# Rebuilding the input stage of a state-space scan: own banks, straight-line code, another home for its loads

### What is the reference?

```python
xz = xs @ in_proj_w.T
xc, z = jnp.split(xz, 2, axis=-1)
xp = jnp.pad(xc, ((K - 1, 0), (0, 0)))
xc = silu(sum((xp[k:k + n] * conv_w[:, k] for k in range(K))) + conv_b)
dbc = xc @ x_proj_w.T
dt = softplus(dbc[:, :DT_RANK] @ dt_proj_w.T + dt_proj_b)
Bm = dbc[:, DT_RANK:DT_RANK + D_STATE]
Cm = dbc[:, DT_RANK + D_STATE:]
# scan: h = exp(dt*A)*h + dt*xc*Bm ;  y = (h @ Cm + xc*D) * silu(z)
```

### What does the change do?

In the input stage the x and z halves get banks of their own, the step's bias becomes a row of its product (a row of ones in `dbc`), and the 32 rows to be split are brought by four transfers onto 128 partitions. Row buffer and outputs are doubled, the loop becomes straight-line code, and SyncE issues the loads of rows. The weights that can be are loaded during the phase before. In the scan, the weights of the next phase are issued after the first chunk's loads, and the loads and inputs of a fifteenth chunk are left out.

```diff
+def mamba_weights(sp, A, M, sem):
+    sp.dma_start(M.inw[:, :, :], A["in_wT"].rearrange("(c p) f -> p c f", p=P)).then_inc(sem, 16)
+    ...
@@ spread_scores, sync
             sp.dma_start(v[:, :, :], A["v_d"].rearrange("(p c) h -> p c h", p=P)).then_inc(vl, 16)
+            mamba_weights(sp, A, M, ml)
             sp.wait_ge(out_r, 1)
@@ mamba_in, sync
-            store_szq(0)
-            with sp.Fori(1, NCH) as i:
-                c.wait(prt_r)
-                store_parts(i - 1)
-                c.wait(dtu_r)
-                store_steps(i - 1)
-                store_szq(i)
-                c.turn()
+            def load(i):
+                if i > 1:
+                    sp.wait_ge(xt_r, 2 * (i - 1))
+                sp.dma_start(xs[:, i % 2, :, :], rows(A["xs_d"], TB)[:, i * NB:(i + 1) * NB, :]).then_inc(xl[i % 2], 16)
+            def spread_rows(i):
+                sp.wait_ge(dbs_r, i + 1)
+                if i:
+                    sp.wait_ge(prt_r, i)
+                for q in range(QS):
+                    sp.dma_start(raw[q * RQ:(q + 1) * RQ, :], dbc[NR:48, q * TQ:(q + 1) * TQ]).then_inc(raw_l, 16)
+            load(0)
+            load(1)
+            ...
+            store_szq(0)
+            for i in range(1, NCH + 1):
+                if i + 1 < NCH:
+                    load(i + 1)
+                spread_rows(i - 1)
+                store_parts(i - 1)
+                store_steps(i - 1)
+                if i < NCH:
+                    store_szq(i)
@@ mamba_in, tensor
-            def body(i, first, last):
-                if not last:
-                    c.wait(xT_r)
-                    project_in(i, 0)
-                if not first:
-                    c.wait(xcs_pe)
-                    ...
-                if not last:
-                    turned(i + 1)
-                if not first:
-                    c.wait(dbs_pe)
-                    c.wait(dp_f)
-                    ...
-                if not last:
-                    project_in(i, 1)
+            for i in range(NCH + 1):
+                if i:
+                    steps_in(i - 1)
+                if i + 1 < NCH:
+                    turned(i + 1, 0)
+                if i:
+                    steps(i - 1)
+                if i + 1 < NCH:
+                    turned(i + 1, 1)
+                if i < NCH:
+                    project_z(i)
+                if i + 1 < NCH:
+                    project_x(i + 1)
@@ mamba_in, scalar
-            def turned(i):
-                c.wait(xt_r)
-                load((i + 1) % NCH)
-                ...
-                    for h in range(2):
-                        ch.mark(act.activation(ab[:, h, :], dp[:, h, 0:TC], ACT.Abs, bias=vec[:, 1, h, :]))
+            def magnitude(i):
+                act.wait_ge(dt_r, i + 1)
+                ch.step(act.activation(ab[:, :, :], dp[:, :, 0:TC], ACT.Abs))
+            for i in range(NCH + 1):
+                if i:
+                    scan_rows(i - 1)
+                if i + 1 < NCH:
+                    turned(i + 1, 0)
+                if i:
+                    magnitude(i - 1)
+                if i + 1 < NCH:
+                    turned(i + 1, 1)
+                if i:
+                    softplus(i - 1)
+                if i < NCH:
+                    gates(i)
+                if i + 1 < NCH:
+                    conv_rows(i + 1)
@@ mamba_in, vector (order conv(i), steps(i - 1), direct(i) as before)
-                for h in range(2):
-                    ch.mark(dve.tensor_scalar(rl[:, h, :], dp[:, h, 0:TC], vec[:, 1, h, :], 0.0, ALU.add, ALU.max))
-                ...
-                ch.step(dve.tensor_tensor(dtu[:, 0:2, :], rl[:, :, :], lg[:, :, :], ALU.add))
+                ch.step(dve.scalar_tensor_tensor(out=dtu[:, b, 0:2, :], in0=dp[:, :, 0:TC], scalar=0.0, in1=lg[:, :, :],
+                                                 op0=ALU.max, op1=ALU.add))
@@ edges_and_scan, sync
-                    if g == 1:
+                    if g == 1 and i + 1 < NCH:
 ...
+            body(0, True)
             combine_weights(sp, A, W, cw_l)
-            chunks(body)
+            for i in range(1, NCH):
+                body(i, False)
```

More of the change, by code:

```diff
@@ L166, in combine_weights @@
         sp.dma_start(t[:, :, :], w.rearrange("(c p) f -> p c f", p=P)).then_inc(sem, 16)
+def mamba_weights(sp, A, M, sem):
+    sp.dma_start(M.inw[:, :, :], A["in_wT"].rearrange("(c p) f -> p c f", p=P)).then_inc(sem, 16)
+    sp.dma_start(M.xpw[:, :, :], A["xp_wT"].rearrange("(c p) f -> p c f", p=P)).then_inc(sem, 16)
+    sp.dma_start(M.cw[:, :, :], A["conv_w"].rearrange("(h p) k -> p h k", p=P)).then_inc(sem, 16)
+    for j, v in enumerate((A["conv_b"], A["Dp"])):
+        sp.dma_start(M.vec[:, j, :, 0], halves(v), allow_slow_non_contiguous=True).then_inc(sem, 16)
 def constants(nc, A, K):
@@ L199, in front @@
     with ExitStack() as ctx:
[L200 to L203, removed]
+        wt = Phase(nc, "miw", ctx)
+        M = Shared()
+        M.inw = wt.sb("inw", [P, 2, 2 * D])
+        M.xpw = wt.sb("xpw", [P, 2, 48])
+        M.cw = wt.sb("cw", [P, 2, 4])
+        M.vec = wt.sb("vec", [P, 2, 2, 1])
+        with ExitStack() as rows_ctx:
+            ph = Phase(nc, "frt", rows_ctx)
+            xn = ph.sb("xn", [P, NT, D])
+            project_and_rank(nc, A, K, xn)
+            spread_scores(nc, A, K, xn, M)
+        clear_semaphores(nc)
+        mamba_in(nc, A, K, M)
 def project_and_rank(nc, A, K, xn):
@@ L684, in _, with spread_scores @@
                 act.wait_ge(pj_w[j], 16 * NG)
-def spread_scores(nc, A, K, xn):
+def spread_scores(nc, A, K, xn, M):
     with ExitStack() as ctx:
@@ L706, in spread_scores @@
         dl, sl, vl, hd, mx_r, top_r, tc_r, tw, dch, ach = ph.sems("dl sl vl hd mx_r top_r tc_r tw dch ach")
-        seg_r, sq_r, out_r, sw, xs = ph.sems("seg_r sq_r out_r sw xs")
+        seg_r, sq_r, out_r, sw, xs, ml = ph.sems("seg_r sq_r out_r sw xs ml")
         block = ph.block()
@@ L723, in _ @@
             sp.wait_ge(tw, 16)
+            sp.wait_ge(ml, 16 * 5)
         @block.gpsimd
@@ L794, in halves, with mamba_in @@
     return ap.rearrange("(h p) -> p h", p=P)
-def mamba_in(nc, A, K):
+def mamba_in(nc, A, K, M):
+    QS, RQ = 4, 48 - NR
+    TQ = TC // QS
+    BIAS = 64
+    assert QS * RQ == P
     with ExitStack() as ctx:
         ph = Phase(nc, "min", ctx)
[L805 to L811, removed]
+        dtw = ph.sb("dtw", [BIAS + 1, D])
+        xs = ph.sb("xs", [TB, 2, NB, D])
+        xsT = ph.sb("xsT", [P, 2, 2, TC])
         xcb = ph.sb("xcb", [P, 2, 3 + TC])
         cv = ph.sb("cv", [P, 2, TC])
[L814 to L817, removed]
+        xcs = ph.sb("xcs", [P, 2, 2, TC])
+        dbc = ph.sb("dbc", [BIAS + 1, TC])
+        raw = ph.sb("raw", [P, TQ])
+        rest = ph.sb("rest", [P, 2, TQ])
+        parts = ph.sb("parts", [P, 3, TQ], BF16)
         ab = ph.sb("ab", [P, 2, TC])
@@ L821, in mamba_in @@
         pl = ph.sb("pl", [P, 2, TC])
-        rl = ph.sb("rl", [P, 2, TC])
         small = ph.sb("small", [P, 2, TC], I32)
[L824 to L827, removed]
+        dtu = ph.sb("dtu", [P, 2, 4, TC])
+        szq = ph.sb("szq", [P, 2, 4, TC])
+        xt = ph.ps("xt", [P, 512])
+        ix = ph.ps("ix", [P, 2, 512])
+        iz = ph.ps("iz", [P, 2, 512])
         dp = ph.ps("dp", [P, 2, 512])
@@ L829, in mamba_in @@
         db = ph.ps("db", [P, 512])
[L830 to L833, removed]
+        wz, dl = ph.sems("wz dl")
+        xt_r, xt_f, xT_r, ix_r, ix_f, iz_r, iz_f, xc_r, xcb_f, cv_r = ph.sems("xt_r xt_f xT_r ix_r ix_f iz_r iz_f xc_r xcb_f cv_r")
@@ L834, in mamba_in @@
+        xcs_r, xcs_f, sz_r, db_r, dbs_r, raw_l, raw_c, dt_r, dp_f = ph.sems("xcs_r xcs_f sz_r db_r dbs_r raw_l raw_c dt_r dp_f")
+        ex_r, ex_f, ln_r, prt_r, dtu_r, szq_r, prt_w = ph.sems("ex_r ex_f ln_r prt_r dtu_r szq_r prt_w")
+        xl, dtu_w, szq_w = (ph.sems(f"{n}0 {n}1") for n in ("xl", "dtu_w", "szq_w"))
         dch, ach, pch = ph.sems("dch ach pch")
         block = ph.block()
[L837 to L850, removed]
@@ L852, in nothing, with landed @@
-        def nothing(i):
-            pass
+        def landed(eng, sem):
+            for b in range(2):
+                eng.wait_ge(sem[b], 16 * len(range(b, NCH, 2)))
         @block.sync
         def _(sp):
[L857 to L863, removed]
-            def store_szq(i):
[L866 to L873, removed]
@@ new lines, in store_parts, with store_steps @@
+            def store_parts(i):
+                sp.wait_ge(prt_r, i + 1)
+                for q in range(QS):
+                    at = i * TC + q * TQ
+                    sp.dma_start(A["dbs_d"][:, at:at + TQ].rearrange("(j r) t -> r j t", j=3),
+                                 parts[q * RQ:(q + 1) * RQ, :, :]).then_inc(prt_w, 16)
+            def store_steps(i):
+                sp.wait_ge(dtu_r, i + 1)
+                sp.dma_start(A["dtu_d"][:, i, :, :].rearrange("p b t -> p (b t)"),
```

(275 more changed lines are left out.)

### What does the profiler show before the change?

One profiled execution on the slowest core, in us unless ns is written; L12 is line 12 of the kernel. 1 busy time (PEld: TensorE's weight loads), 2 busy tenths in 40 slices (PEclk: granted clock), 3 DMA queues, 4 the chain that ended last, 5 costly groups with the idle time before them and its releaser, 6 DMA issues. The chain is left out here.

```text
span 3093.3 us, 35005 instructions
## 1 busy us (share of the span) xinstructions
PE 2340.5 (76%) x9966; PEld 1557.6 (50%) x9966; DVE 2321.7 (75%) x3369; ACT 1401.8 (45%) x3267; POOL 1856.5 (60%) x1627
## 2 busy tenths in 40 slices
PE   7977037763788888888888888548988937999994
PEld 6833013322444444444444444235766626888883
DVE  8778428885999999999999999559999741125555
ACT  2288025563666666566666665324444411222220
POOL 5578432225788877777887778546577451134544
PEclk8989568876999999999999999868988958999997
DMA  5370523336677677776776777722333235678985
GB/s 175 100 301 13 156 83 130 135 128 201 193 202 205 189 205 205 203 199 190 207 202 192 205 203 199 157 80 69 111 116 102 79 110 204 236 269 315 328 304 181
DMA packets 420746, 547.55 MB, mean 177 GB/s; under 512 B 142574, under 2 KB 361321, under 8 KB 409833
## 3 DMA queue, kind: packets, MB, share of 16 engines
q0 software_dynamic: 67152, 230.31, 24.5%
q1 hardware_dynamic: 217870, 177.68, 18.9%
q10 hardware_dynamic: 135548, 137.49, 13.6%
HBM read 313.76 MB, written 231.58 MB: 176 GB/s over the span
## 5 line engine op out<-in xcount | busy, mean ns | idle before, releaser
L1233 POOL DMA_INDIRECT run_pay<-table,run_ids x798 | 960.3, 1203 | 243.3 <-issue 233.6
L1307 PE MATMUL run_ep<-run_pay,run_mask 128*128 128x260 f32 x1568 | 439.0, 397 | 46.9 <-ACTq L1414 46.9
L1564 DVE TENSOR_TENSOR_SCAN run_hh<-run_da,run_dbx 128x898 f32<-128x898 f32 x224 | 452.3, 2019 | 0.0
L1413 ACT ACTIVATE run_ob<-run_ep 128x260 f32<-128x260 f32 x784 | 300.9, 384 | 302.3 <-PE run_ep L1307 258.8
L1297 PE MATMUL run_ys<-run_hc,k_ident 128*128 128x448 f32 x896 | 406.1, 582 | 0.5 <-DVE run_hc L1521 0.5
L1307 PEld LDWEIGHTS run_ep<-run_pay,run_mask 128*128 128x128 f32 x1568 | 278.2, 190 | 205.6 <-issue 127.6
L2442 ACT ACTIVATE exp_hT<-exp_hp,exp_w 128x256 f32<-128x256 f32 x256 | 100.3, 475 | 428.8 <-PE exp_hp L2411 428.8
L1389 ACT ACTIVATE run_da<-run_dt,run_a_neg 128x448 f32<-128x448 f32 x450 | 272.8, 653 | 0.1
L1521 DVE TENSOR_TENSOR run_hc<-run_hh,run_cc 128x896 f32<-128x896 f32 x224 | 242.6, 1083 | 16.6 <-PE run_cc L1270 4.4
L1513 DVE TENSOR_TENSOR run_pay<-run_pay,run_wp 128x1792 f32<-128x1792 f32 x112 | 225.5, 2014 | 34.7 <-ACT run_pay L1395 34.7
L1297 PEld LDWEIGHTS run_ys<-run_hc,k_ident 128*128 128x128 f32 x896 | 186.6, 208 | 117.4 <-issue 107.3
(11 more groups left out here) (388 smaller groups left out, 4470.2 us busy)
## 6 DMA issues: line engine op xcount, KB each, us to landing
agg_d<-run_ob ACTq DMA_DIRECT2D x112, 910.0 KB, 4.9
disp_d<-prj_zero SPq DMA_DIRECT2D x16, 1024.0 KB
exp_xt<-disp_d SPq DMA_DIRECT2D x64, 256.0 KB, 5.3
eout_d<-exp_yo SPq DMA_DIRECT2D x64, 256.0 KB, 2.8
dtu_d<-min_dtu SPq DMA_DIRECT2D x15, 896.0 KB, 3.6
run_pay<-table,run_ids POOLq DMA_INDIRECT x798, 4.1
szq_d<-min_szq SPq DMA_DIRECT2D x14, 896.0 KB
run_szq<-szq_d SPq DMA_DIRECT2D x14, 896.0 KB, 6.3
```

The costliest lines, as they stand in the source:

```text
L1233: pool.indirect_dma_start(pay[:, g % RING, k, :], None, A["table"], bass.IndirectOffsetOnAxis(ids[:, g % GPC, k:k + 1], 0)).then_inc(gat[g ...
L1307: pe.matmul(ep[:, k % EB, 0:ROW], mask[:, g % 2, k, :], pay[:, g % RING, k, :], start=True, stop=True).then_inc(ep_r, 1)
L1413: ch.step(act.activation(ob[:, g % 2, k, :], ep[:, k % EB, 0:ROW], ACT.Copy))
L1564: ch.mark(dve.tensor_tensor_scan(hh[:, q, :, :].rearrange("p a t -> p (a t)"), da[:, q, :, :].rearrange("p a t -> p (a t)"), dbx[:, q, :, ...
```

### What were the times without the change?

| what | us |
|---|---|
| median of three | 3100.41 |
| the profiled execution | 3094.97, span 3093.3 |
| `mamba_in`, first load issued to the next phase's first instruction | 420.88 to 709.68 |
| silu of the convolution, first and last of 14 chunks | starts 442.3 and 683.6 |
| busy in 463 to 690 (227 us) | PE 158.55, DVE 193.91, ACT 134.28, POOL 52.09 |
| granted TensorE clock there | 0.82 |
| scan and edges | 709.7 to about 1988 |

### What happened to the run time?

New time over old: 1.0158, so slower.

The changed kernel took 3144.39 us, the median of four (3137.29 to 3148.63), against 3100.95 for the kernel before on the same chip: a recorded ratio of 1.0158, 95% interval 1.0142 to 1.0174 (the two medians divide to 1.0140). By the medians it is 43 us slower, on the forecast side and beyond the forecast range.

What follows compares the result with a forecast made beforehand. The prediction took a load loop through four engines to bound the input stage: +35 us, less 4, some 6 and 8 at the scan's start, perhaps 3 given back; net about +14, 3113 us, range 3084 to 3137.

Steps and rivals of the forecast that it cites:

- step product: Input stage, TensorE: the product that the next load's transposes must precede; 1.8 us of each turn.
- The loop: Input stage: load i+2 leaves only after VectorE's last pass of chunk i, and its transposes precede chunk i's step product.
- Its period: Input stage: one turn takes 21.5 us, 2.9 above the present period, over 12 chunks: +35 us.
- two issues and the load: Input stage, SyncE's queue: about 0.9 us for two issues, then 5.1 us for the load.
- VectorE's softplus and the hand-overs: Input stage: VectorE's work after the exponential, less the dropped pass, 7.3 us; two hand-overs 0.7 us.
- The sum of the stage: Input stage: +35 us over 12 chunks, less 4 for one without a load and some 6 for weights and tail.
- The one turn that has no load: Input stage: one chunk without a load gains 4 us.
- earlier weights and a shorter tail: Input stage: weights loaded earlier and a shorter tail gain some 6 us.
- The scan's start: Scan's start: targets and segments come before the weight loads, start near 727 instead of 735: -8 us, perhaps 3 given back.
- The strongest way to the other side: Input stage: if the load lands before TensorE needs it, period is VectorE's 15 us, kernel about 3040 us; faster 0.25.
- a projection behind the shared banks: Input stage: part of VectorE's time outside its busy 194 of 227 us was this wait, which the change removes.

Runs made afterwards that it cites:

- the two other kernels that carry the change: The changed kernel with each load of rows issued one chunk sooner, 3046.36 us, and with it just ahead of the store of the gates, 3117.83 us.

### Why was the prediction right in kind and too small in size?

The main cause: in the changed input stage SyncE issues the load of the rows for chunk i+2 behind the store of chunk i's gates, and TensorE's program puts the transposes of those rows ahead of chunk i's step product. This closes a loop through VectorE, SyncE's queue, TensorE and ScalarE. With it the chunks started 22.74 us apart on average against 18.56 before, TensorE was idle 8 us of that for the load, and the stage grew from 288.8 to 336.7 us. With the load issued one chunk sooner on the same queue and all else as changed, the kernel took 3046.36 us instead of 3144.39; with the late load alone put into the old kernel it took 3180.66 instead of 3100.03.

**The loop: right.** The forecast named this chain (gate pass, issues, load, transposes, step product, exponential, softplus), and its links stand in that order in the trace after.

**Its period: too short, and this step failed.** The forecast added up 21.5 us per turn (its terms make 21.6); the cycle in the trace took 23.6 (gate pass at 589.61 to gate pass at 613.22), and the twelve turns with such a load 23.5 on average (the silu of the convolution at 446.79 to 728.98). Term by term:

| term | forecast | measured |
|---|---|---|
| VectorE's gate pass | 1.28 | 1.28 |
| two issues and the load (590.89 to 597.74) | 6.0 | 6.85 |
| transposes until the step product starts | 0.5 | 0.80 |
| step product | 1.8 | 3.22 |
| its end to the exponential's end, a copy between | 4.0 | 3.95 |
| VectorE's softplus and the hand-overs | 8.0 | 7.51 |

The largest miss, 1.4 us of a net 2.0, is the step product. Its four matmuls took 1.77 us before, and that price was carried into a loop in which TensorE has just stood idle for 8 us. The granted clock in those stretches, before (502.7 to 505.4) and then after (597.7 to 601.8); columns are the stretch and its length, the busy time and count of PE, PEld, DVE, ACT and POOL, the granted clock, the DMA share and GB/s:

```profile
502.70:505.40 2.70, 2.70 (x14) 1.51 (x13) 1.53 (x3) 1.41 (x2) 1.61 (x3) 1.00 1.05 425
```

```profile
597.70:601.80 4.10, 4.06 (x10) 2.32 (x11) 0.00 (x0) 0.54 (x1) 1.62 (x5) 0.50 0.05 11
```

The clock was 1.00 (2.4 GHz) before and 0.50 (1.2 GHz) after. With the load issued a chunk sooner the same product took 1.77 us again, at 1.00. "TensorE: Matmul & The Clock Gate" of the Trainium skill (What's actually happening) tells of a clock gated by how busy TensorE has been recently; the trace agrees, with 8 us of idleness ahead of the low clock. By the rows, the low clock made the loop 1.45 us longer in the product and about 0.3 in the transposes. The trace before already held this price: after a wait of 5.57 us the eight matmuls of a projection took 6.31 us at a granted clock of 0.51 (514.1 to 520.5), where the eight before that wait had taken 3.27 at 1.00.

```profile
505.33 3.27 PE L910 MATMUL min_ip<-min_xsT,min_inw 128*128 x8
...
514.16 6.31 PE L910 MATMUL min_ip<-min_xsT,min_inw 128*128 x8 [5.57 <-ACTq L990]
```

The next miss is the load with its issues, 0.85 us. The forecast took 5.1 us from the old kernel, where ScalarE issued the load 2.6 us after the store of the steps; issued by SyncE 2.0 us after that store and 0.4 behind the store of the gates, 896 KB each, it took 6.3 in the median. The queue alone is not the reason: with the late load alone put into the old kernel, also from SyncE but 2.8 us after the store of the steps, it took 5.0. Counted from that store, the landing comes after some 7.7 us in the old kernel, 7.9 with the late load in it, and 8.4 both as changed and with the load a chunk sooner (estimates from one chunk each and the median landings). So the load seems to wait for the transfer of the two stores ahead of it, which no run separates.

**The sum of the stage: +25 forecast, +47.9 measured.** The twelve turns with a load in the loop cost 59.5 us more than before (12 x 23.52 less 12 x 18.56), where +35 was forecast. The one turn that has no load took 13.4 us and saved 5.2 (4 forecast); earlier weights and a shorter tail saved 1.7 and 4.7 (6 forecast together). This one term, the twelve turns, is where the forecast of the kernel's time mainly failed; the scan's start, next, adds 6 us.

**The scan's start: -8 forecast, at most -2 kept.** Segments and targets did come first and VectorE began 10.7 us sooner, but the gathers of the edges then set the pace of the first chunk: its waits for them came to 19.4 us against 21.6 us for the one wait before, and the last y of the scan lies 1.8 us nearer to that phase's start. The forecast took the earlier first product for time saved, and left out the waits for the gathers behind it. Its whole sum also does not close: +25 for the stage and -8 here make +17, and +20 if 3 of the 8 are lost again; the +14 written comes out only if those 3 us are counted as a further gain.

**The strongest way to the other side: the right size for another kernel.** The forecast held that without the loop the period would be VectorE's 15 us and the time 3040 us. With the load issued a chunk sooner it was 14.88 us and 3046.36 us. So the rest of the rebuild is worth about 54 us, and the place of one load hid it. The reason given was in part wrong: the forecast had VectorE wait for a projection behind the shared banks, but in the trace before that wait, 61.2 us in 470 to 680, is TensorE's. VectorE's longest there comes where its own loop turns, and it waited for no other engine (columns: the wait, its total in us, how often, and the longest):

```profile
DVE min_cv L1048 <- DVEq L84: 12.8, 11, 1.2
```

Between one chunk before and one with the load sooner, VectorE lost that wait (1.17 to 0.15 us), the pass that the change drops (1.27), and some 2 us of its convolution (504.09 to 511.07 against 571.62 to 576.52). Before, more than half of that convolution ran beside GpSimd's split, with the load sooner none of it; that this is why it was slower is likely but not shown.

Left open: the profiled execution after reached the input stage 6.2 us later, and was already 6.2 us late when the phase that holds the first changed instruction began. The old kernel with the late load, which shares all of that code, came 2.8 us later, so much of it may be spread between executions; but the two other kernels that carry the change came 6.4 and 6.6 us later, so a cost of the change is not excluded. How much of the load's landing is waiting behind the stores, and how much is sharing the transfer engines with them and with the short transfers behind it, was not separated.

### What carries over to other kernels?

A load that one engine issues behind a store leaves when that store does, and the store leaves when the compute that it waits for is done: here VectorE's gate pass ended at 590.89, the store of the gates left at 590.98 and the load at 591.36, though its buffer had been free since the transposes out of it ended at 555.4. Look at what each issue stands behind, not only at whether a second buffer exists. When a change closes a loop, walk it once around and price each link in the state that the loop itself makes, an idle TensorE's clock above all. "DMA: Bandwidth & Descriptors" of the Trainium skill (Rules for kernel authors) says to issue a transfer early and wait for it late; the trace agrees: the load issued a chunk sooner took the longest to land, 7.1 us, and TensorE no longer waited for it.

### What did the runs show of the hardware that was not expected?

Four matmuls of 448 columns took 1.77 us at a granted clock of 1.00 and 3.22 us at 0.50, so a wait of 8 us for a load cost TensorE 1.45 us more in the product behind it. A load of 448 KB behind two stores of 896 KB took 5.0, 5.1, 6.3 and 7.1 us to land in the median of four kernels, the longer the sooner it followed the first of the two (2.8, 2.6, 2.0 and 1.3 us behind it in one chunk of each). Moving it from behind the second store to just behind the first saved only 0.7 us of landing (6.3 to 5.6).
